# VectorE multiplies and sums half of every group itself, in one instruction a triple

## The edit

VectorE multiplies the first half of each group as before, and ScalarE sums all eight triples of that half. For the second half VectorE runs one instruction a triple that multiplies y by x and adds up the result along the columns; the products themselves go to a buffer that nothing reads. GpSimd no longer halves, and the reductions on VectorE are gone. The end piece is divided in the same manner: its first part is multiplied by VectorE and summed by ScalarE, and its other two parts go through the new instruction. SyncE loads a group in two transfers of 512 KB, and in four of 256 KB for the last five groups; the first and the last five groups stand outside the loop. There are ten warming matmuls where there were six, and the weights are loaded in three transfers where there was one.

```diff
+    HALF = 2 * PIECE
-    ON_ACT = 9
-
-    END_ON_ACT = [2, 2, 2]
-    END_ON_DVE = APART * 2
-    WARM = 6
+    ON_ACT = STEP
+
+    END_SPLIT = [0]
+    WARM = 10
...
-        products = sb("products", [LANES, PRODS, G, D])
+        products = sb("products", [LANES, PRODS, STEP, D])
+        unread = sb("unread", [LANES, PRODS, STEP, D])
...
-            with sp.Fori(0, ROUNDS) as r:
-                freed = {n: sp.snap(r * 2 + n) for n in sorted({times_multiplied(g - RING, STEPS - 1) for g in range(RING)})}
-                for g in range(RING):
+            def load(g, first, parts):
+
+                size = G // parts
+                for a in range(0, G, size):
+                    sp.dma_start(x_ring[:, g, a:a + size, :], wide(first + a, size)).then_inc(x_loaded[g][a // PIECE], 16)
+
+            load(0, 0, 2)
+            with sp.Fori(0, ROUNDS - 1) as r:
+                freed = {n: sp.snap(r * 2 + n) for n in sorted({times_multiplied(g - RING, STEPS - 1) for g in range(1, RING + 1)})}
+                for g in range(1, RING + 1):
                     sp.wait_ge(multiplied[place(g, STEPS - 1)], freed[times_multiplied(g - RING, STEPS - 1)])
-                    for q in range(QUARTERS):
-                        sp.dma_start(x_ring[:, g, q * PIECE:(q + 1) * PIECE, :],
-                                     wide(r * (RING * G) + (g * G + q * PIECE), PIECE)).then_inc(x_loaded[g][q], 16)
+                    load(g % RING, r * (RING * G) + g * G, 2)
+            for g in range(GROUPS - RING + 1, GROUPS):
+                sp.wait_ge(multiplied[place(g, STEPS - 1)], times_multiplied(g - RING, STEPS - 1))
+                load(g % RING, g * G, QUARTERS)
...
+            for g in range(RING):
+                for q in range(1, QUARTERS, 2):
+                    pool.sem_inc(x_loaded[g][q], 16 * (ROUNDS - (g > 0)))
...
-                for g in range(RING):
-                    pool.wait_ge(multiplied[place(g, STEPS - 1)], done[times_multiplied(g, STEPS - 1)])
-                    halve(products[:, g % PRODS, ON_ACT:G, :]).then_inc(halved[g % PRODS], 1)
...
-                    multiply(0)
-                    before = (g - 1) % PRODS
-                    dve.wait_ge(halved[before], done[times_halved(g - 1)])
-                    nc.vector.tensor_reduce(lane_sums[:, bass.ds(r * (RING * G) + (PAD - G + g * G + ON_ACT), G - ON_ACT)],
-                                            products[:, before, ON_ACT:G, 0:D // 2], AX.X, ALU.add)\
-                      .then_inc(dve_summed[before], 1)
-                    multiply(1)
+                    nc.vector.tensor_tensor(products[:, g % PRODS, :, :], y[:, (g * STEPS) % BUFS, :, :],
+                                            x_ring[0:LANES, g, 0:STEP, :], ALU.mult)\
+                      .then_inc(multiplied[place(g, 0)], 1)
+                    dve.wait_ge(y_ready[place(g, 1)], this)
+                    dve.wait_ge(multiplied[place(g, 1)], done[times_multiplied(g - PRODS, 1)])
+                    for u in range(STEP):
+                        last = nc.vector.scalar_tensor_tensor(
+                            unread[:, g % PRODS, u, :], y[:, (g * STEPS + 1) % BUFS, u, :], 1.0,
+                            x_ring[0:LANES, g, STEP + u, :], ALU.mult, ALU.mult,
+                            accum_out=lane_sums[:, bass.ds(r * (RING * G) + (PAD + g * G + STEP + u), 1)])
+                    last.then_inc(multiplied[place(g, 1)], 1)
             for i in range(APART):
...
+                for u in range(ENDS[i]):
+                    at = PAD + END + u * APART + i
+                    nc.vector.scalar_tensor_tensor(end_products[:, u, i, :], y_end[i][:, u, :], 1.0,
+                                                   x_end[0:LANES, u, i, :], ALU.mult, ALU.mult,
+                                                   accum_out=lane_sums[:, at:at + 1]).then_inc(end_dve_summed, 1)
...
-            act.dma_start(w_lanes[:, :], bass.AP(w.tensor, 0, [[0, K], [F, F], [1, F]])).then_inc(w_loaded, 16)
+            for k in range(K):
+                act.dma_start(w_lanes[k * F:(k + 1) * F, :], w).then_inc(w_loaded, 16)
...
-                    for k in range(STEPS):
-                        a, b = k * STEP, min((k + 1) * STEP, ON_ACT)
-                        act.wait_ge(multiplied[place(g, k)], done[times_multiplied(g, k)])
-                        last = sums(products[:, g, a:b, :], b - a, t * (PRODS * G) + (PAD + g * G + a))
-                    last.then_inc(act_summed[g], 1)
+                    act.wait_ge(multiplied[place(g, 0)], done[times_multiplied(g, 0)])
+                    sums(products[:, g, :, :], STEP, t * (PRODS * G) + (PAD + g * G)).then_inc(act_summed[g], 1)
```

More of the change, by code:

```diff
@@ L62, in masked_gram_logit_kernel @@
     assert REST and GROUPS % RING == 0 and RING == 2 * PRODS and PLACES == 2 * BUFS and max(ENDS) <= PIECE
-    assert END + END_ON_DVE == SUMS - (sum(ENDS) - sum(END_ON_ACT)) and APART <= BUFS
+    assert APART <= BUFS and STEP == HALF and QUARTERS == 4 and STEPS == 2
     assert CHUNK <= 128 and LAST <= 128
@@ L87, in times_summed @@
         return g // PRODS + 2
-    def times_halved(g):
-        return g // PRODS + 1 + (g % PRODS == PRODS - 1)
     ctx = ExitStack()
@@ L136, in masked_gram_logit_kernel @@
         act_summed = [sem(f"act_summed_{s}") for s in range(PRODS)]
-        halved = [sem(f"halved_{s}") for s in range(PRODS)]
-        dve_summed = [sem(f"dve_summed_{s}") for s in range(PRODS)]
         staged = sem("staged")
-        quartered = sem("quartered")
         end_y_ready = sem("end_y_ready")
@@ L190, in _ @@
             pool.memset(x_end[0:LANES, ENDS[REST_PIECE] - 1, REST_PIECE, :], 0.0).then_inc(end_cleared, 1)
-            pool.memset(lane_sums[:, 0:PAD - G + ON_ACT], 0.0).then_inc(pad_cleared, 1)
+            pool.memset(lane_sums[:, 0:PAD], 0.0).then_inc(pad_cleared, 1)
             pool.wait_ge(ones_filled, 1)
@@ L197, in _ @@
                                base=F, pattern=[[F, K]], channel_multiplier=-1).then_inc(ones_ready, 1)
-            def halve(prods, width=D):
-                left, right = prods[:, :, 0:width // 2], prods[:, :, width // 2:width]
-                return nc.gpsimd.tensor_tensor(left, left, right, ALU.add)
+            for g in range(RING):
+                for q in range(1, QUARTERS, 2):
+                    pool.sem_inc(x_loaded[g][q], 16 * (ROUNDS - (g > 0)))
             pool.sem_inc(totals_ready, 1)
@@ L206, in _ @@
                 turn = pool.snap(r + 1)
-                done = {n: pool.snap(r * 2 + n) for n in sorted({times_multiplied(g, STEPS - 1) for g in range(RING)})}
-                summed = pool.snap(r * 2 + times_summed(RING - BACK - 1))
-                for g in range(RING):
-                    pool.wait_ge(multiplied[place(g, STEPS - 1)], done[times_multiplied(g, STEPS - 1)])
-                    halve(products[:, g % PRODS, ON_ACT:G, :]).then_inc(halved[g % PRODS], 1)
[L212 to L220, removed]
+                g = RING - BACK - 1
+                summed = {n: pool.snap(r * 2 + n) for n in sorted({times_summed(g), times_multiplied(g, 1)})}
+                pool.wait_ge(act_summed[g % PRODS], summed[times_summed(g)])
+                pool.wait_ge(multiplied[place(g, 1)], summed[times_multiplied(g, 1)])
+                pool.wait_ge(totals_ready, turn)
+                nc.gpsimd.tensor_copy(staged_sums[:, :], lane_sums[:, bass.ds(r * CHUNK, CHUNK)]).then_inc(staged, 1)
         @block.tensor
@@ L261, in _ @@
             pe.wait_ge(act_summed[FINAL % PRODS], times_summed(FINAL))
-            pe.wait_ge(dve_summed[FINAL % PRODS], times_summed(FINAL))
-            pe.wait_ge(end_act_summed, APART)
-            pe.wait_ge(end_dve_summed, 1)
+            pe.wait_ge(end_act_summed, len(END_SPLIT))
+            pe.wait_ge(end_dve_summed, sum(ENDS[i] for i in range(APART) if i not in END_SPLIT))
             nc.tensor.matmul(end_totals[:, :], lane_sums[:, PAD + EARLY:PAD + SUMS], batch_ones[:, :],
@@ L270, in _ @@
             nc.vector.memset(zeros[:, :], 0.0).then_inc(zeros_ready, 1)
-            nc.vector.memset(products[:, PRODS - 1, ON_ACT:G, 0:D // 2], 0.0).then_inc(halved[PRODS - 1], 1)
             for p in range(PLACES):
@@ L274, in _ @@
                     dve.sem_inc(multiplied[p], AHEAD[p])
-            for s in range(PRODS):
-                dve.sem_inc(dve_summed[s], 1)
             dve.wait_ge(mask_ready, 1)
-            dve.wait_ge(w_loaded, 16)
+            dve.wait_ge(w_loaded, 16 * K)
             nc.vector.tensor_tensor(weights[:, :].rearrange("l (c f) -> l c f", c=K),
@@ L282, in _ @@
             with dve.Fori(0, ROUNDS) as r:
-                done = {1: dve.snap(r * 2 + 1), 2: dve.snap(r * 2 + 2)}
+                done = {n: dve.snap(r * 2 + n) for n in (1, 2, 3)}
                 for g in range(RING):
                     this = done[g // PRODS + 1]
[L287 to L292, removed]
-                    dve.wait_ge(act_summed[g % PRODS], this)
```

(38 more changed lines are left out.)

## What the kernel has to compute

```python
# r_x: (2048, 40, 128) float32, W: (40, 40) float32
mask = jnp.triu(jnp.ones((F, F), dtype=x.dtype), k=1)
gram = jnp.einsum('bfd,bgd->bfg', x, x)
logit = jnp.einsum('bfg,fg->b', gram, W * mask)
return logit[:, None]          # (2048, 1)
```

## The kernel as it stood

| what | before |
|---|---|
| time, median of 3 runs | 166.03 us |
| the profiled execution's own time | 166.13 us |
| its span | 164.4 us |
| TensorE matmul busy | 157.8 us (96%) |
| VectorE busy | 126.1 us (77%) |
| ScalarE busy | 118.3 us (72%) |
| GpSimd busy | 51.4 us (31%) |
| rate of the DMA in nearly every slice | 290 to 292 GB/s |
| matmul by `weights` (L225) | 336, mean 613 ns |
| multiply of eight triples (L290) | 84, mean 1223 ns |
| reduction of seven halved triples (L299) | 42, mean 609 ns |
| sum of one triple on ScalarE (L325) | 378, mean 295 ns |
| loads of x_ring | 168 of 256 KB, 5.4 us from issue to landing |

### Profiler output for the unedited kernel

The page is one execution under the profiler, slowest core; times in us unless marked ns, Lnnn a source line. Parts: engine busy times, 40 slices in busy tenths (PEclk is TensorE's granted clock), DMA queues, the critical chain, the costliest instruction groups (busy, mean ns, idle before and its releaser), DMA issues.

```text
span 164.4 us, 3043 instructions
## 1 busy us (share of the span) xinstructions
PE 157.8 (96%) x370; PEld 59.9 (36%) x370; DVE 126.1 (77%) x136; ACT 118.3 (72%) x770; POOL 51.4 (31%) x62
## 2 busy tenths in 40 slices
PE   7799999999999999999999999999999999999980
PEld 6334444444444443332323333333323243333330
DVE  1077888787887878888877888888788888877893
ACT  3056868788777888678777767777786677877782
POOL 3003423234332234322233422223343232233340
PEclk9999999999999999999999999999999999999998
DMA  3999999999999999999999999999999999999920
GB/s 104 285 291 290 292 291 291 291 290 291 290 290 290 290 290 290 290 290 291 290 290 290 290 290 291 290 290 291 290 290 290 290 290 290 290 290 291 290 56 2
DMA packets 90984, 44.79 MB, mean 272 GB/s; under 512 B 3606, under 2 KB 90982, under 8 KB 90982
## 3 DMA queue, kind: packets, MB, share of 16 engines
q1 hardware_dynamic: 90856, 44.76, 113.5%
q10 hardware_dynamic: 125, 0.02, 0.1%
HBM read 44.76 MB, written 0.01 MB: 272 GB/s over the span
## 4 chain that ended last, share of the span: by engine, by line
PE 87%; issue 5%; DVE 2%; DMA 2%; POOL 1%; POOLq 0%; DVEq 0%
PE y L225 87%; DMA w_lanes<-in_L_rec_W_dram 2%; DVE products L290 1%; POOL products L201 1%; DVE lane_sums L315 0%; POOLq L94 0%; DVE lane_sums L299 0%; PE totals L251 0%; DVE lane_sums L311 0%; DVE weights L279 0%; POOL staged_sums L217 0%; PE end_totals L265 0%; DVE end_logits L319 0%; DVEq L289 0%; POOLq L217 0%
## 5 line engine op out<-in xcount | busy, mean ns | idle before, releaser
L225 PE MATMUL y<-x_ring,weights 120*120 120x512 f32 x336 | 152.1, 613 | 0.9 <-DVE weights L279 0.9
L325 ACT ACTIVATE products<-products 120x128 f32<-120x128 f32 x378 | 111.2, 295 | 40.8 <-DVE products L290 40.8
L290 DVE TENSOR_TENSOR products<-y,x_ring 120x1024 f32<-120x1024 f32 x84 | 102.7, 1223 | 31.7 <-PE y L225 31.7
L225 PEld LDWEIGHTS y<-x_ring,weights 120*120 120x120 f32 x336 | 54.3, 184 | 93.5 <-DMA x_ring<-in_r_x_dram 56.5
L201 POOL TENSOR_TENSOR products<-products 120x448 f32<-120x448 f32 (+1 forms) x43 | 48.4, 1125 | 108.2 <-DVE products L290 108.1
L325 ACT ACTIVATION_READ_ACCUMULATOR products<-products x378 | 70.5, 187 | 0.0
L299 DVE TENSOR_REDUCE lane_sums<-products 120x448 f32 x42 | 25.6, 609 | 0.0
L234 PE MATMUL y<-zeros 120*120 120x128 f32 x12 | 2.9, 433 | 1.1 <-DVE zeros L270 1.1
L251 PEld LDWEIGHTS totals<-batch_ones,staged_sums 120*96 120x96 f32 x14 | 2.3, 162 | 3.6 <-issue 3.6
L234 PEld LDWEIGHTS y<-zeros 120*120 120x120 f32 x12 | 2.6, 319 | 1.1 <-DVE zeros L270 1.1
L331 ACT ACT_TABLE_LOAD x1 | 1.3, 1283 | 2.2 <-issue 2.2
(11 more groups left out here) (18 smaller groups left out, 4.1 us busy)
## 6 DMA issues: line engine op xcount, KB each, us to landing
x_ring<-in_r_x_dram SPq DMA_DIRECT2D x168, 256.0 KB, 5.4
x_end<-in_r_x_dram SPq DMA_DIRECT2D x2, 192.0 KB, 4.6
x_end<-in_r_x_dram SPq DMA_DIRECT2D x1, 256.0 KB, 5.4
x_end<-in_r_x_dram SPq DMA_DIRECT2D x1, 40.0 KB, 4.6
w_lanes<-in_L_rec_W_dram ACTq DMA_DIRECT2D x1, 18.8 KB
out_dram<-logits SPq DMA_DIRECT2D x1, 0.8 KB
out_dram<-logits SPq DMA_DIRECT2D x1, 6.8 KB
out_dram<-end_logits SPq DMA_DIRECT2D x1, 0.5 KB
```

Of the source, the lines that this page charges most:

```text
L225: return nc.tensor.matmul(into, weights[:, :], moving, start=True, stop=True)
L290: nc.vector.tensor_tensor(products[:, g % PRODS, a:b, :], y[:, (g * STEPS + k) % BUFS, :, :], x_ring[0:LANES, g, a:b, :], ALU.mult)\
L325: last = nc.scalar.activation(prods[:, j, :], prods[:, j, :], ACT.Copy, accum_out=lane_sums[:, bass.ds(first_sum + j * apart, 1)])
```

## Expected

The prediction took the loads to bound the steady stretch, with VectorE just within their pace. From 166.0 us it took 1.1 for fewer completion writes and 0.1 for the end, giving 164.8 us, between 162.3 and 169.0.

## Measured

Change in run time: -0.24%.

| | before | after |
|---|---|---|
| time, median of 20 runs each | 166.20 us | 165.72 us |
| ratio, 95% interval | | 0.9976 (0.9966 to 0.9986) |
| the profiled execution's own time, span | 166.13, 164.4 us | 165.51, 163.8 us |
| VectorE busy | 126.1 us | 126.8 us |
| GpSimd busy | 51.4 us | 3.4 us |

The kernel became faster by 0.24%, 0.40 us (0.23 to 0.57). The two profiled executions lie 0.62 us apart, partly because that of the kernel after was the fastest of its 20. These lines of the page after show the busy times, the DMA rate in 40 slices and the packets.

A forecast was written before the change was run, and what follows sets the result against it.

The forecast's parts named there:

- The loads set the pace, and VectorE stays within it: Steady stretch: loads are the limit; a group of 16 triples costs VectorE 3.38 us against the 3.59 us group time.
- One triple with its sum takes 0.28 us: Second half of each group on VectorE: multiply plus sum readout estimated at 0.28 us a triple, eight triples a group.
- 0.20 us for the multiply alone: VectorE's 128-column instruction, without reading out the sum, was estimated at about 0.20 us from the 1024-column multiply's 1.14 us.
- the rival in which VectorE becomes the limit at 0.33 us a triple: Steady stretch: VectorE needs 3.78 us a group, giving 174 us; no own chance, slower by over 0.5% had 0.30.
- Half as many completion writes raise the rate by 0.5 to 1%, 1.1 us: Loads throughout the run: half as many, each twice as large, save 0.5 to 1% of 151 us, some 1.1 us.
- The warming matmuls (matmuls of zeros ahead of the first real ones) shorten a backlog that the ring absorbs anyway: Start of the run: more warming matmuls only shorten a backlog that x_ring absorbs anyway; no term in the sum.
- The end gets 0.1 us shorter: End of the run: eight plus seven single-triple instructions replace the last 0.81 us reduction and end say 0.1 us earlier.

## Review

### Why the prediction had the direction and missed the size

The kernel took 165.72 us where 164.8 was forecast, 0.24% faster where 0.7% was forecast. So it fell into the outcome within 0.5%, which had a chance of 0.20; faster by over 0.5% had 0.50. The main cause of the gain is the new loads, by their start and not by their rate: with them alone the kernel gained 0.55 us (ratio 0.9967, 0.9955 to 0.9979), no less than with the whole change (0.40 us; the intervals overlap), with 1,680 KB moved by 8 us where it was 1,536 and 290 GB/s from then on in both. So the direction came out by luck: the higher rate that was to carry it did not come, and the forecast had no term for the first microseconds of the loads. With only the sums divided anew the kernel lost 0.45 us (1.0027, 1.0013 to 1.0042).

- **The loads set the pace, and VectorE stays within it: right.** The rate from 12 to 150 us is 290 GB/s in both kernels and in the six made of parts of the change. VectorE needs 2.82 us for a group that comes every 3.54 us, and waits for TensorE as before.
- **One triple with its sum takes 0.28 us: too high.** It takes 0.21 us. The forecast's 0.20 us for the multiply alone was close, but it put the read of the sum behind the multiply, as on ScalarE, where a pair takes 0.29 us. On VectorE the read (0.08 us) starts together with the next triple's multiply. So the rival in which VectorE becomes the limit at 0.33 us a triple was far off. The Trainium skill ("VectorE: DVE Perf Modes", "Two Vector instructions with no wait between them") says that an operation that writes its accumulator is two instructions; the trace agrees, with 336 reads beside 336 multiplies.
- **Half as many completion writes raise the rate by 0.5 to 1%, 1.1 us: this step failed.** A group's loads went from four transfers to two, and stayed at four in the last five groups, 94 in place of 168 in all. Packets under 512 B fell from 3,606 to 2,448 and the rate stayed at 290 GB/s. The Trainium skill ("DMA: Bandwidth & Descriptors", "Anatomy of one DMA — SWDGE (gpsimd) path") calls the semaphore write on trn2 essentially free; that section tells of transfers issued by GpSimd, and these are SyncE's, but the trace agrees. In the place of a higher rate stands a better start of the kernel after: 1,704 KB by 8 us against 1,536, and 0.53 us less to move after 156 us. The first load was issued at 0.82 us, where it was at 1.16, and each issue queues twice as much. The larger transfers seem to matter more than the earlier issue: with only the first group's loads moved ahead of the loop, still at 256 KB a transfer, the kernel gained 0.12 us (ratio 0.9993, 0.9979 to 1.0007). But its profile, of one of its fastest runs, had 1,672 KB by 8 us, about as many as the kernel with all the new loads (1,680), and no kernel had the larger transfers with the late first issue. So which of the two sets the start, and how, stays open.
- **The warming matmuls (matmuls of zeros ahead of the first real ones) shorten a backlog that the ring absorbs anyway: nothing clear speaks against it.** The weights were ready at 6.45 us instead of 4.63, and VectorE still began its first multiply at 8.83 us (before 8.87), because the matmuls then started every 0.43 us instead of 0.85; the granted clock reads 1.00 in that window in both. In the profiles of both kernels with ten warming matmuls the first real ones start 0.43 us apart, and in those of all six with six 0.85 us apart, the one with only the weights in three transfers among them; ten warming matmuls alone were not tried. With the new loads and sums but six warming matmuls and one transfer of the weights, VectorE's first multiply came at 10.24 us. Ten warming matmuls and three transfers of the weights together, on top of the new loads, moved the ratio from 0.9967 to 0.9963 with the old sums, and from 0.9988 to 0.9976 with the new ones; these intervals overlap.
- **The end gets 0.1 us shorter: more on VectorE, nothing clear in the run.** From TensorE's first weight load for the end piece to VectorE's last copy it takes 4.56 us where it took 4.84. But from that copy to the end of the span it took 2.3 to 2.6 us in the five profiles with the old sums and 2.6 to 3.0 us in the three with the new ones, so that the whole end took some 7.2 to 7.5 us with either (7.38 us in the profile before, 7.16 in the one after). The difference behind the copy is of the size of that in SyncE's wait for the last store, which was 1.3 to 1.6 us with the old sums and 1.6 to 2.0 us with the new ones. The last store is issued 1.35 us after the one before it where it was 2.30 us, because VectorE gets to copying the logits later and is done with the last sums earlier. That the nearness of the two stores causes the longer wait was not tried.
- **What the new sums cost stays open.** With the sums alone, the longer span in the profile is late data: TensorE came to the end piece 0.51 us later than before, with 1,496 KB by 8 us. That lateness is not tied to the new sums, for the kernel with only the weights in three transfers was as late in its profile, its slowest run (157.51 us, 1,456 KB). With the new loads and the new sums together there was no such lateness (156.85 us against 156.82 with the loads alone), and the loss came behind the last copy. Why all 12 runs with the sums alone were slow as a group was not found.

### What to carry to other kernels

Where transfers run at one steady rate from start to end, the time is the start of the stream, the bytes at that rate, and the tail: ask first whether a change moves the rate at all, then how many bytes have come after the first microseconds. Time removed from an engine that waits for data was worth nothing here in the middle, and at the end it has to be counted up to the end of the span, last store included. A change made of several parts can hide a loss: each part was worth timing alone.

### What was not expected of the hardware

The bytes that the first 8 us fall short are not caught up in the 150 us that follow: the rate from 12 to 150 us is 290 GB/s in all eight profiles, whatever came before. Roughly, the more had come by 8 us, the sooner TensorE came to the end piece: at 157.02 to 157.53 us in the three profiles with 1,456 to 1,536 KB, at 156.80 to 156.85 us in the three with 1,672 to 1,696 KB, and at 156.64 and 156.24 us with 1,704 and 1,744 KB. With 256 KB transfers the time varies from run to run (165.63 to 166.69 us over 35 runs), with 512 KB less (165.58 to 166.09 over 12); that it is the start that varies is argued from the profiles and not shown for the other runs.
